# Moving ScalarE's wait for the projection weights from its first instruction to the first turned output

### What does this kernel compute?

```python
xx = jnp.pad(x, ((0, 0), (1, 0), (0, 0)))[:, :-1] - x          # x is layer-normalised
xxx = x + xx * time_maa_x
m = jnp.tanh(xxx @ maa_w1).reshape(b, t, 4, -1)
m = jnp.einsum('btfd,fdc->fbtc', m, maa_w2)
xw, xk, xv, xr = (x + xx * (time_maa_f + m[f]) for each f)      # shortened
r, k, v = xr @ Wr, xk @ Wk, xv @ Wv
w = time_decay + jnp.tanh(xw @ decay_w1) @ decay_w2
...                                                             # recurrence over chunks of 64
y = (y - mu) / jnp.sqrt(var + 1e-05) * ln_g + ln_b
return y @ Wo
```

### What does the change do?

The wait of ScalarE for the three loads counted by ld_proj moves from ahead of its first instruction, the warming Tanh, into the first call of turn_y. The other engines' waits and every order stay as they are.

```diff
                     def turn_y(row, i):
                         b = late.wait_fill(act, ("yT", row, i))
+                        if row == 0 and i == 0:
+                            act.wait_ge(ld_proj, 3 * 16)
                         for a in range(NH):
                             last = act.activation(YT[:, a * P:a * P + P], b[:, a * P:a * P + P], ACT.Identity,
                                                   bias=LNA[:, 1, a:a + 1], scale=LNA[:, 0, a:a + 1])
...
-                    act.wait_ge(ld_proj, 3 * 16)
                     act.wait_ge(warm, 1)
                     act.activation(WARM[:, 1:2], WARM[:, 0:1], ACT.Tanh)
                     follow(ORDER_1, ffn.on_scalar(act), stages)
```

### What did one profiled run look like?

How to read it: one execution, slowest core, us unless ns; L and a number is a source line. 1 busy time by engine, 2 the same in 40 slices (tenths; PEclk the granted TensorE clock), 3 DMA queues, 4 the chain that set the end, 5 groups by cost and what they waited for, 6 DMA issues and landing times.

```text
span 698.2 us, 11440 instructions; the slowest of 8 cores (687.3 to 698.2 us)
## 1 busy us (share of the span) xinstructions
PE 599.0 (86%) x4526; PEld 373.7 (54%) x4526; DVE 434.3 (62%) x882; ACT 244.9 (35%) x501; POOL 247.8 (35%) x221
## 2 busy tenths in 40 slices
PE   1798886987899999787989979965699999979996
PEld 0274332764456666464545556754476666645654
DVE  3443669887957766466479964489945445773433
ACT  0346832415233323254523315510222222423332
POOL 1042588634335322237543326530102121223232
PEclk9997878987789999989999999985699999999999
DMA  7700003000021012020422020110212110114220
GB/s 215 236 1 0 1 18 118 3 0 1 1 77 32 31 46 61 1 91 13 96 92 73 33 62 6 22 37 1 60 19 92 35 43 32 30 33 120 61 61 31
DMA packets 35783, 34.71 MB, mean 50 GB/s; under 512 B 19601, under 2 KB 25810, under 8 KB 35218
## 3 DMA queue, kind: packets, MB, share of 16 engines
q1 hardware_dynamic: 35730, 33.98, 16.8%
HBM read 30.69 MB, written 3.28 MB: 49 GB/s over the span
## 4 chain that ended last, share of the span: by engine, by line
PE 35%; DVE 9%; DMA 5%; POOL 2%; ACT 2%; issue 2%; SPq 1%; POOLq 0%; DVEq 0%
PE bank L350 13%; PE bank L387 7%; PE bank L1601 2%; PE bank L1585 2%; PE bank L1591 2%; PE bank L1499 2%; PE bank L1571 2%; DMA fb_spread<-fb_weights 2%; PE bank L1547 2%; PE bank L1529 1%; DMA solved<-t_scratch 1%; POOL fb_hp L470 1%; DVE q L1733 1%; DVE fb_h L566 1%; DVE fb_th L557 1%
## 5 line engine op out<-in xcount | busy, mean ns | idle before, releaser
L470 POOL TENSOR_TENSOR fb_hp<-fb_h,fb_hp 128x512 f16<-128x512 f32 x54 | 64.5, 1195 | 165.8 <-ACT fb_hp L459 165.8
L387 PE MATMUL bank<-WD,fb_hp 128*128 128x256 f16 x648 | 80.3, 273 | 8.0 <-POOL fb_hp L470 7.9
L387 PEld LDWEIGHTS bank<-WD,fb_hp 128*128 128x128 f16 x648 | 61.6, 98 | 28.9 <-POOL fb_hp L470 13.7
L557 DVE TENSOR_TENSOR fb_th<-fb_th,fb_spread 128x512 f32<-128x512 f32 x48 | 36.4, 758 | 62.8 <-ACT fb_th L451 50.4
L459 ACT CAST fb_hp<-fb_h 128x512 f16<-128x512 f32 x54 | 33.4, 618 | 87.7 <-DVE fb_h L566 87.6
L350 PE MATMUL bank<-fb_xt,WU 128*128 128x512 f16 x216 | 54.6, 383 | 2.6 <-DVE fb_h L566 2.6
L350 PE MATMUL bank<-fb_xt,WG 128*128 128x512 f16 x216 | 56.0, 390 | 0.1
L451 ACT ACTIVATE fb_th<-bank,FS 128x512 f32<-128x512 f32 x54 | 37.1, 687 | 45.0 <-PE bank L350 45.0
L566 DVE SCALAR_TENSOR_TENSOR fb_h<-bank,FU,fb_th 128x512 f32<-128x512 f32 x54 | 40.5, 749 | 8.5 <-PE bank L350 3.9
L470 POOL TENSOR_TENSOR gate_down<-gate_down 128x512 f16<-128x512 f32 x18 | 21.3, 1185 | 53.6 <-ACT gate_down L459 53.6
L268 POOL TENSOR_TENSOR ve<-ve,consts 128x1 f32<-128x1 f32 (+1 forms) x20 | 16.0, 800 | 66.2 <-DVE ve L263 63.2
(11 more groups left out here) (321 smaller groups left out, 1286.5 us busy)
## 6 DMA issues: line engine op xcount, KB each, us to landing
fb_spread<-fb_weights SPq DMA_DIRECT2D x48, 256.0 KB, 3.2
up<-fa_weights SPq DMA_DIRECT2D x12, 256.0 KB, 3.2
gate_down<-in_gate SPq DMA_DIRECT2D x1, 2304.0 KB, 15.1
up<-in_up SPq DMA_DIRECT2D x1, 2304.0 KB, 20.7
gate_down<-in_down SPq DMA_DIRECT2D x1, 2304.0 KB, 10.4
X<-in_x SPq DMA_DIRECT2D x2, 512.0 KB, 13.7
WR<-in_w_rkvo SPq DMA_DIRECT2D x1, 1024.0 KB, 7.7
gate_down<-fa_weights SPq DMA_DIRECT2D x4, 256.0 KB, 3.0
```

The costliest lines, as they stand in the source:

```text
L387: last = pe.matmul((YA, YB)[t // 2][:, (t % 2) * C:(t % 2) * C + C], self.hp[:, e % 2, ph, t * P:t * P + P], WD[:, pw, e, :], start=e == 0 ...
L470: eng.tensor_tensor(self.hp[:, e % 2, 1, :], self.h[:, :], self.hp[:, e % 2, 0, :], ALU.subtract)\
L557: dve.tensor_tensor(th, th, self.spread[r % SLOTS], ALU.mult).then_inc(self.s["wd"], 1)
```

### How long did it take before?

| | |
|---|---|
| median of 3 runs | 698.86 us (697.61, 698.86, 762.05) |
| profiled execution, its own time | 700.01 us |
| span of its slowest core, core 1 | 698.2 us (all cores 687.3 to 698.2) |
| mean granted TensorE clock, core 1 | 0.922 (all cores 0.910 to 0.938) |
| busy, core 1 | PE 599.0 us, DVE 434.3, ACT 244.9, POOL 247.8 |
| gate and up weights issued | 9.87 and 10.41 us into the span |

### What was predicted before the run?

The prediction took the start to be bound by one chain of waits, not throughput. The 4.8 us gained at xx, less a few tenths, gave 698.9 - 4.6 = 694.3 us, with 690.5 to 698.0 in 8 of 10 cases.

### What happened to the run time?

Faster: a run takes 0.59% less time than it did.

| | before | after |
|---|---|---|
| median of 14 runs each | 697.63 us | 692.74 us |
| ratio, 95% interval | | 0.9941 (0.9923 to 0.9958) |
| profiled execution, its own time | 700.01 us | 693.71 us |
| spans of the cores in it | 687.3 to 698.2 us, mean 691.8 | 682.5 to 691.9 us, mean 685.8 |
| granted TensorE clock, mean of the eight cores | 0.927 | 0.925 |

The kernel is faster by 0.59%, with an interval of 0.42 to 0.77%; 0.0059 x 697.6 is 4.1 us. In some executions of every kernel the cores of one die (cores 0 to 3 or 4 to 7), or of both, show a lower granted clock and the time is some per cent longer (the 762.05 and 718.09 us of the kernel before count among these), and the ratios leave these out. The slowest core of the profiled execution is core 3 now; it was core 1.

What follows compares the result with a forecast made beforehand.

Steps and rivals of the forecast that it cites:

- The copies will be released by the transposes, and VectorE's work on the decay weights becomes the last release of xx: Kernel start: ScalarE copies at about 12.5 and 13.4 us; VectorE's preparation ends at 14.41, so xx starts at about 14.45.
- In the first 20 us nothing is short of throughput: Kernel start: one chain of load, normalising, transposing, copying and mixing sets the time; ScalarE stands until 18.48 us for constants.
- 4.8 us are gained at xx: VectorE's first xx moves from 19.26 to about 14.45 us, gaining 4.8 of the 5.1 us that the copies gain.
- Neither big load holds the chain: Gate-weight squares end at 29.2 us, before the decay copy is ready at 30.2; up weights land at 31.1, before squares at 35.8.
- The rest starts when its producers are done, so the gain arrives nearly whole: Everything behind the start: the 4.8 us reach the end less a few tenths where the orders rub.
- The wait costs nothing at the turned output: At the first turned y, the wait's new place, the loads have long landed, so it should cost nothing.
- The clock could take it all: TensorE on the slowest core: a grant lower by 0.01 adds about 6 us over 599 us of matmuls, giving 700 us.
- 694.3 us, 4.6 less than 698.9: Whole kernel: forecast time of 694.3 us, from 698.9 less 4.6; chance 0.96 for within 2%.

### Why was the prediction right, and where its steps were off?

The main cause: ScalarE's two first copies out of PSUM, on which VectorE's first xx and the whole chain behind it depend, stood behind a wait for loads that they do not read. With the wait moved the first xx starts at 13.4 us in place of 17.0 (mean of the eight cores), the router of the first expert layer at 165.0 in place of 168.9, and the kernel takes 0.9941 of its time (0.9923 to 0.9958), 4.1 us less. When VectorE alone was held for the same loads and ScalarE was left free, xx lay at 16.1 us and the gain was gone (1.0004, 0.9952 to 1.0056); when ScalarE waited for the loads right behind its two first copies, xx lay at 13.7 us and the router at 165.8 (one execution); when ScalarE was held longer, for the gate weights, so that xx came 8.1 us later, the router came 8.6 us later and the kernel took 1.0125 of its time (1.0008 to 1.0242).

- **The copies will be released by the transposes, and VectorE's work on the decay weights becomes the last release of xx.** Right, on all eight cores: xx followed the first copy by 1.05 to 2.57 us and its own preparation at once. With that preparation put behind, xx followed the copy by 0.72 us, at 12.6 us.
- **In the first 20 us nothing is short of throughput.** So for the compute engines, but not for the loads: on core 1 of the kernel before the DMA engines were busy for 0.90 to 0.97 of the time from 4 to 20 us. It did no harm to the sum, since the copies no longer wait for those loads.
- **4.8 us are gained at xx.** This term was too large. It was read from core 1, the core that ended last, and there the loads landed at 18.5 us; on the other seven they landed at 15.4 to 16.6. Core 1 was also the last to issue the last of them, at 9.35 us against 7.1 to 8.6. The gain at the first copy was 4.4 us on the mean and at xx 3.6, between 1.9 and 4.7 by core. The 18.5 us belonged to one core in one execution; with VectorE held for the same loads it was core 6 whose xx came late, at 18.9 us.
- **Neither big load holds the chain.** This step missed, in small. The sum set ScalarE's squares of the gate weights, done at 29.2 us, against dt, the copy for the decay behind them, ready at 30.2, on core 1 again. In the changed kernel ScalarE waited 2 to 5.6 us for the gate weights, and on two cores (5 and 7) dt started 0.5 and 0.9 us behind the end of TensorE's product for it, held by the squares. With VectorE's preparation put behind the mixing and xx another 0.86 us earlier, three cores lost 2.0 to 2.5 us there, and dt started no earlier on the mean (28.5 us against 28.4). What decides it on a core, beside xx itself, is how late its gate weights land and how long the eight 32x512 products ahead of dt take, 3.1 to 5.0 us. For the up weights the step was right: their squares followed the decay exponential at once.
- **The rest starts when its producers are done, so the gain arrives nearly whole.** Right. From the router to the end the mean core took 522.8 us before and 520.9 after, and 520.3 to 524.4 in four other kernels: a scatter of 4 us in single executions, with no drift that the change explains. A delay that was made larger shows it best: with xx 8.1 us later the mean span grew by 7.4 us in one execution, and by 9.1 us, with a standard error of 1.0, over all dies at a granted clock of 0.915 or more.
- **The wait costs nothing at the turned output.** Right: the first one starts at 81.4 to 88.2 us on the eight cores and is released by TensorE.
- **The clock could take it all.** It did not: the mean granted clock was 0.927 before and 0.925 after in the profiled executions, and 0.924 over all 14 of the changed kernel. The price put on it, 6 us for 0.01, was an estimate and a little high: in the kernel before one die at a clock of 0.783 took 761.8 us and the 15 dies at 0.915 or more (mean 0.925) 690.7, which is 5.0 us for 0.01.
- **694.3 us, 4.6 less than 698.9.** Measured: 692.7, within the range, and 4.1 us less by the ratio. The path was right; that the number came out so near is in part luck. The term at xx was 1.2 us too large on the mean, but the interval of the measured gain, 2.9 to 5.4 us, holds 3.6 as well as 4.6 and cannot tell them apart. Nor does the gain at the router, 4.0 us, which differs from the 3.6 at xx by less than such marks scatter. And the reference itself came out at 697.6 over 14 runs, 1.2 us below the 698.9 that the sum started from.

### What carries over to other kernels?

A wait placed ahead of an engine's first instruction holds everything behind it in that queue; put it ahead of the first instruction that reads the loaded tensor, and look who waits for the instructions that stood in between. The gain is the distance to the next release (here VectorE's preparation, then a load of weights), and it is to be read on every core: the first load, issued at 0.74 us on every core, landed 3 us apart between them. Near the start of a chain without slack, as here, such a delay reaches the end about one for one, which a deliberate longer delay shows better than the small gain itself.

### What did the runs show of the hardware?

- In one execution of the kernel before, the first x was issued at 0.74 us on all eight cores and landed at 4.6 to 7.7 us. The last load of the projection weights' group was issued at 7.1 to 9.4 us, since SyncE's issue of the 2 KB of LNA ahead of it took 1.3 to 3.6 us, and it landed at 15.4 to 18.5 us. Core 1, whose LNA issue was the longest, was the last in both. Issues of core 1:
```profile
5.76 3.55 SPq L701 DMA_DIRECT2D LNA<-in_ln_a  x1
...
9.35 0.47 SPq L701 DMA_DIRECT2D consts<-in_c  x1
```
  and of core 5:
```profile
5.76 1.34 SPq L701 DMA_DIRECT2D LNA<-in_ln_a  x1
7.14 1.00 SPq L701 DMA_DIRECT2D consts<-in_c  x1
```
- Granted clock and length of a matmul did not go together at the start. Four f32 products of 128x512 for dt took 3.67 us on core 1 of the kernel before, at a granted clock of 1.00 (2.4 GHz) from 24 to 34 us, and 3.67 us on core 0, where the grant between 26 and 34 us was 0.50 (1.2 GHz). Eight f32 products of 32x512 took 3.08 us on core 2 of the changed kernel and 4.98 us on core 3, with the grant at 1.00 on both while they ran. No run here looked into why.
